# Selective-scan layer of a conv-attention hybrid: C rows by DMA broadcast, fp32 selection, Silu from its table, centring inside the matmul, and zero matmuls on TensorE

## Chip, cores and metric

One Trainium2 chip, eight cores, one launch. Each image of four is shared by two cores. The metric is the device time of the slowest core in microseconds (us), median of the runs: 1626.41 us before (3 runs, 1626.22 to 1642.85).

## What is computed

The input is four images of 96 channels and 64 x 64 pixels. Four layers follow each other. The change is in layer 0, which in short is:

```python
x_act = silu(gamma * (x - mean) / sqrt(var + EPS) + beta)        # per image and channel
h = windows_8x8(x_act)                                           # 64 windows, channels last
xz = _ln(h) @ in_proj_w;  xc, z = split(xz)                      # 192 channels each
xc = silu(depthwise_conv3x3(xc) + conv_b)
xs = stack([rows, columns, rows reversed, columns reversed])     # K = 4 directions, L = 64
dts, Bs, Cs = split(einsum(xs, x_proj_w))                        # ranks 6, N = 16, N = 16
delta = softplus(einsum(dts, dt_w) + dt_b)
# scan over L, per direction, channel and n of N:
h = h * exp(delta * A) + (delta * u) * B;   y = sum_n(h * C) + D * u
y = _ln(sum of the four directions) * silu(z)
x = x + alpha * unwindow(h + y @ out_proj_w)
```

Layer 1 is a sparse 25 x 25 depthwise convolution on four channels, layers 2 and 3 are linear attention and a quantised feed-forward on tokens. Their code is not touched.

## The kernel before

**Tiling.** `space_block` does layer 0, `token_block` the rest. A core takes the image in 8 chunks of 8 window-rows, 512 positions each (T = 512). A chunk has 32 steps: 4 directions k times 8 pairs n of the 16 state indices. 192 channels times 2 state indices are three tiles of 128 partitions.

**One step**, `main(c, s)` on each engine. ScalarE makes three `decay` tiles as exp(a * delta) (L579, two slots, one step ahead) and copies C from `c_bank` to `c_all` (L586, three slots). TensorE spreads one row of B over the partitions into `b_bank` (L411) and one of C into `c_bank` (L394). The rows are three bf16 parts of the fp32 projection (`parts`, `rows`), selected by 0/1 weights `sel_b`. VectorE multiplies `dd` by `b_bank` into `drive` (L748, two instructions) and scans (L761, two instructions, tiles a+b and c). GpSimd weights the states by C (L852). TensorE adds them over the state indices into `y_a` and `y_b` (L425), three steps later (LAG).

**Beside the steps** stand, by a table STEPS_OF that gives an engine, a piece of work and the steps behind which its parts are issued: `prep` of the next chunk (MEAN and VAR of the small norm, CONV_A and CONV_B, the projections RANK and PROJ, GATE_A and GATE_B), `dt` (six units of delta, 6 ScalarE and 4 GpSimd instructions each, then DMAs from `stage` to `dd`, L342) and `post` of the chunk before (JOIN, centring 0, variance 1, output 2). All share one PSUM bank, `work`. `take_bank` makes TensorE wait until the former reader of the bank is done. Each engine runs its queue strictly in this order. SP has an order of its own, written out by hand.

**What the change touches.** On VectorE: L766 subtracts the mean of the small norm, L780 takes the bf16 part off the projection, L786 and L787 subtract the mean of the large norm, L792 (two instructions) scales it, L797 adds alpha times the result to `image`. On ScalarE: L600 to L605 make the sigmoid as copy, exp, ln, exp. On GpSimd: L868, L877 and L884 multiply by the sigmoid, L890 makes the third bf16 part. On TensorE: L453 and L457 means of the small norm, L466 the taps, three a step in three steps; L485, L489 projections; L498 dt; L503 join; L509, L510 mean and L514, L515 variance of the large norm; L522 to L525 output.

**Order at the start.** `START` runs chunk 0's prep, two dt units, the gates and chunk 1's norm ahead of the first step.

Of the kernel before, what the change touches and what calls it, by code (L numbers as in the profile page):

```python
# [1 line left out]

# [40 lines left out]
CRING = 3  # L43
# [29 lines left out]
TAPS_OF = ((0, 1, 2), (3, 4, 5), (6, 7, 8))  # L73
# [23 lines left out]
    "gpsimd": {  # L97
        ("dt", 2): (1, 1, 2, 3), ("prep", CONV_A): (5, 5), ("dt", 3): (6, 6, 7, 8), ("dt", 4): (9, 9, 10, 11),
        ("post", 1): (12, 13), ("prep", CONV_B): (15, 15), ("dt", 5): (16, 16, 17, 18),
        ("prep", PROJ): (21,), ("dt", 0): (22, 22, 23, 24), ("dt", 1): (24, 24, 25, 26), ("prep", GATE_A): (27,),  # L100
        ("prep", GATE_B): (28,), ("prep", VAR): (30,),
# [3 lines left out]
                        key=lambda place: place[0]) for engine, places in STEPS_OF.items()}  # L105

# [4 lines left out]
def chunk_of(c, what, n):  # L111

    if what == "post":
        return c - 1
    if what == "dt":
        return c + 1 if n < 2 else c
    return c + 2 if n in (MEAN, VAR) else c + 1


def space_block(nc, d, image, chunks):  # L120

    with ExitStack() as ctx:
# [22 lines left out]
        alpha = sb("alpha", [C, 1])  # L145
# [7 lines left out]
        pre = sb("pre", [128, 2, T])  # L153
        sig = sb("sig", [128, 2, T])
# [4 lines left out]
        parts = sb("parts", [128, 3, T], BF16)  # L159
        rows = sb("rows", [96, K, T], BF16)  # L160
# [8 lines left out]
        yln = sb("yln", [128, T])  # L169
# [3 lines left out]
        rest = yln  # L173
        ysq = pre
# [24 lines left out]
        c_bank = ps("c_bank", [128, T])  # L199
# [9 lines left out]

        setup_pe, setup_dve, setup_act, setup_pool = sem("setup_pe"), sem("setup_dve"), sem("setup_act"), sem("setup_pool")  # L210
        prep_loaded, post_loaded, stored = sem("prep_loaded"), sem("post_loaded"), sem("stored")
        b_ready, c_ready, y_added = sem("b_ready"), sem("c_ready"), sem("y_added")
        decay_ready, c_copied = sem("decay_ready"), sem("c_copied")
        driven_ab, driven, scanned_ab, scanned = sem("driven_ab"), sem("driven"), sem("scanned_ab"), sem("scanned")
        weighted, joined = sem("weighted"), sem("joined")
        prep_full, prep_act, prep_dve, prep_pool = sem("prep_full"), sem("prep_act"), sem("prep_dve"), sem("prep_pool")
        dt_full, dt_act, dt_pool = sem("dt_full"), sem("dt_act"), sem("dt_pool")
        post_full, post_act, post_dve, post_pool = sem("post_full"), sem("post_act"), sem("post_dve"), sem("post_pool")
        unit_seen = sem("unit_seen")
        rows_copied = [sem(f"rows_copied{k}") for k in range(K)]  # L220
# [318 lines left out]
        def _(act):  # L539
# [16 lines left out]
            def main(c, s):  # L556
# [3 lines left out]
                if not (c or s):  # L560
                    decays(0, 0)
# [972 lines left out]
```

## Time and profile before

| what | value |
|---|---|
| time, median of 3 | 1626.41 us |
| profiled execution, own time | 1625.25 us |
| its span on the slowest core (7) | 1623.5 us; all cores 1615.9 to 1623.5 us |
| busy: TensorE, VectorE, ScalarE, GpSimd | 1218.7, 1416.4, 1006.0, 1267.0 us |
| granted TensorE clock, mean of core 7 | 0.790 of full |
| DMA | 65.72 MB, queue 1 holds 17.5% of the 16 engines |

Busy shares are means over stages with different limits. The loop over the steps lies between 81 and 1431 us, ahead of it is the setup, behind it the last chunk's output and the token layers. A row that groups instructions shows line, engine, operation, names, shapes and count, then busy time and mean ns of one, then the idle time of the engine just before them, and what ended it. The granted clock is a share of 2.4 GHz; 1.2 GHz is the other level.

### The profile page before, as it was taken

Reading aid. Unit: us, or ns where it says so; the run is one execution under the profiler, and the core shown is the slowest. Engines: PE = TensorE matmul, PEld = TensorE weight load, DVE = VectorE, ACT = ScalarE, POOL = GpSimd, SP = SyncE. Lnnn points to the kernel's source line nnn. Section 1 sums busy time; section 2 is a strip of 40 time slices with the busy share of each in tenths; the row PEclk is TensorE's granted clock in tenths of the full one; section 3 lists DMA queues with packets and bytes.
Section 4 is the critical chain, followed back from the end, with each engine's and each line's share of the span. In section 5 each row is a group of like instructions: output and inputs, shape, how many; then the busy total and the mean of one; then the engine's idle time right before and its main releaser. Section 6 shows DMA issues by size and latency. Waiting matters only on the chain. (4 is left out here: it accounts for less than half of the span.)

```text
span 1623.5 us, 12406 instructions; the slowest of 8 cores (1615.9 to 1623.5 us)
## 1 busy us (share of the span) xinstructions
PE 1218.7 (75%) x3330; PEld 327.2 (20%) x3330; DVE 1416.4 (87%) x1266; ACT 1006.0 (62%) x1703; POOL 1267.0 (78%) x573
## 2 busy tenths in 40 slices
PE   4677778877877787877877788778877676662986
PEld 1122112211221121211221122112211111110432
DVE  2199999999999999999999999999999999934374
ACT  3476667666566757675766666667676665422583
POOL 3289998989799989988898888998989888631352
PEclk9678768886888678877987788877886876765997
DMA  5212121212112212121121212121212121002000
GB/s 143 57 36 52 31 55 34 52 26 59 35 33 48 46 28 52 26 59 39 29 49 31 67 27 52 32 55 34 52 26 59 34 41 38 1 5 56 1 1 20
DMA packets 28544, 65.72 MB, mean 40 GB/s; under 512 B 7701, under 2 KB 12153, under 8 KB 28346
## 3 DMA queue, kind: packets, MB, share of 16 engines
q1 hardware_dynamic: 28474, 64.93, 17.5%
q8 instruction: 27, 0.44, 0.1%
q14 instruction: 43, 0.35, 0.1%
HBM read 8.81 MB, written 2.55 MB: 7 GB/s over the span
## 5 line engine op out<-in xcount | busy, mean ns | idle before, releaser
L852 POOL TENSOR_TENSOR hs<-hs,c_all 128x1536 f32<-128x1536 f32 x256 | 882.7, 3448 | 160.3 <-DVE hs L761 142.3
L761 DVE TENSOR_TENSOR_SCAN hs<-decay,drive 128x1024 f32<-128x1024 f32 (+1 forms) x512 | 866.6, 1731 | 0.8 <-ACT decay L579 0.8
L579 ACT ACTIVATE decay<-dd,a_neg 128x504 f32<-128x504 f32 x768 | 491.9, 703 | 309.4 <-DVE hs L761 309.0
L748 DVE TENSOR_TENSOR drive<-dd,b_bank 128x1024 f32<-128x1024 f32 (+1 forms) x512 | 461.0, 944 | 16.5 <-PE b_bank L411 16.0
L425 PE MATMUL y_a<-hs,fold 128*64 128x512 f32 x1024 | 356.2, 782 | 4.3 <-POOL hs L852 3.9
L411 PE MATMUL b_bank<-rows,sel_b 96*128 96x512 bf16 x256 | 119.4, 467 | 233.7 <-DVE drive L748 231.2
L425 PE MATMUL y_b<-hs,fold 128*64 128x512 f32 x512 | 186.1, 816 | 0.0
L394 PE MATMUL c_bank<-rows,sel_b 96*128 96x512 bf16 x256 | 117.7, 460 | 68.3 <-ACT c_all L586 65.5
L586 ACT ACTIVATE c_all<-c_bank 128x512 f32<-128x512 f32 x256 | 147.6, 576 | 16.8 <-PE c_bank L394 16.6
L466 PE MATMUL work<-pad,w_tap 97*128 97x512 f32 x270 | 155.2, 722 | 2.9 <-POOL pad L861 2.9
L411 PEld LDWEIGHTS b_bank<-rows,sel_b 96*128 96x128 bf16 x256 | 25.3, 99 | 525.8 <-DVE drive L748 452.9
L425 PEld LDWEIGHTS y_a<-hs,fold 128*64 128x64 f32 x1024 | 58.8, 157 | 119.7 <-issue 106.5
L466 PEld LDWEIGHTS work<-pad,w_tap 97*128 97x128 f32 x270 | 62.1, 231 | 65.3 <-issue 64.1
L425 PEld LDWEIGHTS y_b<-hs,fold 128*64 128x64 f32 x512 | 48.2, 181 | 110.6 <-issue 108.6
L498 PE MATMUL work<-dts,w_dt 32*128 32x512 f32 (+1 forms) x96 | 68.2, 797 | 2.7 <-DVE yln L780 1.5
L394 PEld LDWEIGHTS c_bank<-rows,sel_b 96*128 96x128 bf16 x256 | 25.9, 101 | 213.9 <-ACT c_all L586 144.3
L649 ACT ACTIVATE ex<-work 128x512 f32<-128x512 f32 x48 | 28.4, 592 | 58.8 <-PE work L498 32.8
L898 POOL TENSOR_TENSOR low<-low,ex 128x512 f32<-128x512 f32 x46 | 58.3, 1268 | 1.0
L906 POOL TENSOR_TENSOR stage<-stage,xs 128x512 f32<-128x512 f32 x46 | 58.7, 1275 | 0.0
L903 POOL TENSOR_TENSOR stage<-stage,low 128x512 f32<-128x512 f32 x46 | 58.5, 1272 | 0.0
L900 POOL TENSOR_TENSOR stage<-lg,stage 128x512 f32<-128x512 f32 x46 | 58.4, 1270 | 0.0
L1369 POOL TENSOR_TENSOR xa<-xa,tok_rs 96x512 f32<-96x512 f32 x16 | 20.7, 1297 | 44.3 <-ACT tok_rs L1298 44.3
(182 smaller groups left out, 1121.5 us busy)
## 6 DMA issues: line engine op xcount, KB each, us to landing
dd<-stage SPq DMA_DIRECT2D x192, 256.0 KB, 4.4
rows<-parts SPq DMA_DIRECT2D x96, 32.0 KB, 1.9
image<-in_x SPq DMA_DIRECT2D x4, 384.0 KB, 7.4
act_scratch<-hs SPq DMA_DIRECT2D x1, 1536.0 KB, 7.9
hact<-act_scratch SPq DMA_DIRECT2D x8, 192.0 KB, 2.6
hprep<-act_scratch SPq DMA_DIRECT2D x7, 192.0 KB, 2.4
strips<-field_scratch SPq DMA_DIRECT2D x4, 286.0 KB, 5.3
tokens_out<-tok_out SPq DMA_DIRECT2D x4, 192.0 KB, 2.2
```

What stands on the lines that cost most here:

```text
L394: pe.matmul(c_bank[:, :], sel_b[:, NPAIRS + n, :], rows[:, k, :], start=True, stop=True).then_inc(c_ready, 1)
L411: pe.matmul(b_bank[:, :], sel_b[:, n, :], rows[:, k, :], start=True, stop=True).then_inc(b_ready, 1)
L425: return pe.matmul(dst, fold[:, :], src, start=s < 1 + (t == TILES - 1), stop=t < TILES - 1 and s == NS - 1, skip_group_check=True)
L466: i = pe.matmul(bank[:, :], w_tap[:, t, m, :], pad[:, :, m // 3:m // 3 + PS, m % 3:m % 3 + PS], start=m == 0, stop=m == 8)
L498: pe.matmul(work[:, :], w_dt[ranks, v, :], dts[ranks, :], start=True, stop=True).then_inc(dt_full, 1)
L579: i = act.activation(dst[:, :, lo:hi], src[:, :, lo:hi], ACT.Exp, scale=a_neg[:, k, t, n:n + 1])
L586: act.activation(c_all[:, at(c, NS, s) % CRING, :], c_bank[:, :], ACT.Copy).then_inc(c_copied, 1)
L748: dve.tensor_tensor(drive[:, tiles, :], dd[:, place_no(c, k) % PLACES, tiles, 1, :], b_bank[:, :].rearrange("p (o t) -> p o t", o=1).broad ...
L761: dve.tensor_tensor_scan(dst, dec, drv, 0.0, ALU.mult, ALU.add).then_inc(scan_done, 1)
L852: pool.tensor_tensor(r, r, c_all[:, at(c, NS, s) % CRING, :].rearrange("p (o t) -> p o t", o=1).broadcast_to([128, TILES, T]), ALU.mult).t ...
L903: pool.tensor_tensor(tile[:, 0, :], tile[:, 0, :], low[:, n % 2, :], ALU.add).then_inc(dt_pool, 1)
L906: pool.tensor_tensor(tile[:, 1, :], tile[:, 0, :], xs[:, c % 2, 2 if kind else k % 2, :], ALU.mult).then_inc(dt_pool, 1)
```

## The change

Six edits in `space_block`:

1. **C rows by DMA.** The projection stays fp32 in `proj` (two slots). It is stored in HBM (`crow`), and for each step SP loads two rows, each repeated over 64 partitions, into `c_all` (four slots). `c_bank`, its matmul and ScalarE's copy are gone. SP follows a table of its own.
2. **B in fp32.** `sel` selects from 32 rows of fp32 (four passes) instead of 96 of bf16 (one pass). `parts`, `rows`, their DMAs, L780 and L890 are gone.
3. **Silu from its table** by ScalarE straight from PSUM, with a table load ahead and one behind.
4. **The convolutions' own bank** `spare` (the former `c_bank`), and taps in five parts.
5. **Centring in the matmul.** The weights are identity minus mean (`centre_c`, `centre_d`, `minus_d`). ScalarE squares and copies the centred data. The large norm's centring has two parts, one after the other in `work`.
6. **Output.** alpha is multiplied into `w_out` and `ident_alpha` once. TensorE adds `image` too, and ScalarE copies `work` to `image`.

And TensorE gets matmuls of zeros (`fill`) into `y_a`, a number for each step from `fills`.

```diff
-CRING = 3
+CRING = 4
-TAPS_OF = ((0, 1, 2), (3, 4, 5), (6, 7, 8))
+TAPS_OF = ((0, 1), (2, 3), (4, 5), (6,), (7, 8)), ((0, 1), (2,), (3, 4), (5, 6), (7, 8))
...
     "vector": {
-        ("dt", 0): (None,), ("dt", 1): (None,), ("post", 0): (6,), ("post", 1): (10,), ("prep", PROJ): (19,),
-        ("prep", MEAN): (26,), ("post", 2): (31,),
+        ("dt", 0): (None,), ("dt", 1): (None,), ("post", 1): (11,),
     },
...
+    "sync": {
+        ("late", 0): (3,), ("prep", MEAN): (4,), ("dt", 2): (7,), ("dt", 3): (12,), ("dt", 4): (15,), ("dt", 5): (22,),
+        ("prep", PROJ): (23,), ("dt", 0): (28,), ("dt", 1): (30,),
+    },
...
+OWN, KEEP, ROOM = 10.5, 19, 22
+PASSES = {("prep", RANK): 8, ("prep", PROJ): 8, ("post", 0): 8, ("post", 1): 8, ("post", 2): 16}
+def fills():
+    left, out = 0, []
+    for s in range(NS):
+        work = left + OWN + sum(passes(what, n, part) for step, what, n, part in PARTS["tensor"] if step == s)
+        out.append(max(0, math.ceil(KEEP - work)))
+        left = max(0, work - ROOM)
+    return out
...
+            def store_c(c):
+                sp.wait_ge(prep_act, at(c, PA, ACT_PROJ))
+                if c >= 2:
+                    sp.wait_ge(weighted, at(c - 2, NS, NS))
+                sp.dma_start(d["crow"][c % 2], proj[:, c % 2, :]).then_inc(crow_out, 16)
+            def load_c(c, s):
+                k, n = STEPS[s]
+                slot, turn = at(c, NS, s) % CRING, at(c, NS, s) // CRING
+                if turn:
+                    sp.wait_ge(weighted, at(c, NS, s - CRING + 1))
+                if s == 0:
+                    sp.wait_ge(crow_out, 16 * (c + 1))
+                for half in range(2):
+                    row = 32 * k + N + half * NPAIRS + n
+                    sp.dma_start(c_all[half * DB:(half + 1) * DB, slot, :],
+                                 d["crow"][c % 2, row:row + 1, :].broadcast_to([DB, T])).then_inc(c_loaded[slot], 16)
...
-                if s or c:
-                    pe.wait_ge(c_copied, at(c, NS, s))
-                pe.matmul(c_bank[:, :], sel_b[:, NPAIRS + n, :], rows[:, k, :], start=True, stop=True).then_inc(c_ready, 1)
+                if s > LAG or (c and s < LAG):
+                    fill(FILL[s - 1])
...
+                for _ in range(n):
+                    pe.matmul(y_a[:, :], nothing.broadcast_to([128, 128]), nothing.broadcast_to([128, T]), start=False, stop=False,
+                              skip_group_check=True)
...
-                pe.matmul(b_bank[:, :], sel_b[:, n, :], rows[:, k, :], start=True, stop=True).then_inc(b_ready, 1)
+                ranks = slice(32 * k, 32 * k + 32)
+                pe.matmul(b_bank[:, :], sel[ranks, n, :], proj[ranks, c % 2, :], start=True, stop=True).then_inc(b_ready, 1)
...
-                act.activation(pre[0:m, t, :], bank[0:m, :], ACT.Copy).then_inc(prep_act, 1)
-                act.activation(sig[0:m, t, :], bank[0:m, :], ACT.Exp, scale=-1.0).then_inc(prep_act, 1)
...
+                act.preload_act_table_set("silu_and_others")
+                if i < 2:
+                    by_rows, by_cols = (slice(0, DB), slice(DB, 128)) if t else (slice(0, 128), slice(0, 128))
+                    act.activation(xs[by_rows, c % 2, 2 * t, :], bank[by_rows, :], ACT.Silu).then_inc(prep_act, 1)
+                    act.activation(xs[by_cols, c % 2, 1 + t, :].rearrange("p (w j i) -> p w i j", w=NP, j=PS),
+                                   bank[by_cols, :].rearrange("p (w i j) -> p w i j", w=NP, i=PS), ACT.Silu).then_inc(prep_act, 1)
+                else:
+                    act.activation(gate[0:m, c % 2, t, :], bank[0:m, :], ACT.Silu).then_inc(prep_act, 1)
+                act.preload_act_table_set("natural_log_exp_and_others")
...
+                    act.activation(sq[:, :], work[0:C, :], ACT.Square).then_inc(prep_act, 1)
+                    act.activation(cent[:, :], work[0:C, :], ACT.Copy).then_inc(prep_act, 1)
...
+                    pe.matmul(work[:, :], centre_d[:, :], y[:, 0, :], start=True, stop=False)
+                    i = pe.matmul(work[:, :], minus_d[0:DB, :], y[0:DB, 1, :], start=False, stop=True)
+                elif n == 0:
+                    take_bank(post_act, at(c, QA, CENTRED))
+                    pe.matmul(work[0:DB, :], centre_d[0:DB, 0:DB], y[0:DB, 1, :], start=True, stop=False)
+                    i = pe.matmul(work[0:DB, :], minus_d[:, 0:DB], y[:, 0, :], start=False, stop=True)
...
+                    pe.matmul(work[0:C, :], ident[0:C, 0:C], image[:, c * T:(c + 1) * T], start=True, stop=False)
+                    pe.matmul(rows_first, ident_alpha[:, :], windows(hact[:, :]), start=False, stop=False)
```

TensorE's queue at the first steps of chunk 1, before (`c_bank` and `b_bank` are the two selections, `w_tap` the convolution, `fold` the sums over the state indices):

```order
L498 MATMUL work<-dts,w_dt 128x512
L394 MATMUL c_bank<-rows,sel_b 128x512
L425 MATMUL y_a<-hs,fold 64x8x8x8 x2
L411 MATMUL b_bank<-rows,sel_b 128x512
L466 MATMUL work<-pad,w_tap 128x512 x3
L394 MATMUL c_bank<-rows,sel_b 128x512
L425 MATMUL y_a<-hs,fold 64x8x8x8 x2
L425 MATMUL y_b<-hs,fold 64x8x8x8 x2
L411 MATMUL b_bank<-rows,sel_b 128x512
L466 MATMUL work<-pad,w_tap 128x512 x3
```

and the same place of the queue now:

```order
L533 MATMUL work<-dts,w_dt 128x512
L501 MATMUL spare<-pad,w_tap 128x512 x2
L458 MATMUL y_a<-hs,fold 64x8x8x8 x2
L444 MATMUL b_bank<-proj,sel 128x512
L501 MATMUL spare<-pad,w_tap 128x512 x2
L458 MATMUL y_a<-hs,fold 64x8x8x8 x2
L458 MATMUL y_b<-hs,fold 64x8x8x8 x2
L444 MATMUL b_bank<-proj,sel 128x512
L501 MATMUL spare<-pad,w_tap 128x512 x2
L458 MATMUL y_a<-hs,fold 64x512 x2
```

The taps start a step earlier, two between neighbouring `b_bank`, and the selection of C is gone from between them.

ScalarE's queue of chunk 1 around the first convolution's sigmoid or Silu and the dt unit of step 5, before (`ex` is the unit's first instruction):

```order
L579 ACTIVATE decay<-dd,a_neg 128x8x63 x3
L586 ACTIVATE c_all<-c_bank 128x512
L600 ACTIVATE pre<-work 128x512
L601 ACTIVATE sig<-work 128x512
L603 ACTIVATE sig<-sig 128x512
L605 ACTIVATE sig<-sig 128x512
L579 ACTIVATE decay<-dd,a_neg 128x8x63 x3
L586 ACTIVATE c_all<-c_bank 128x512
L649 ACTIVATE ex<-work 128x512
```

and now:

```order
L623 ACTIVATE decay<-dd,a_neg 128x8x63 x6
L635 ACT_TABLE_LOAD
L638 ACTIVATE xs<-spare 128x512
L639 ACTIVATE xs<-spare 128x8x8x8
L643 ACT_TABLE_LOAD
L685 ACTIVATE ex<-work 128x512
L686 ACTIVATE stage<-work 128x512
L688 ACTIVATE ex<-ex 128x512
L690 ACTIVATE low<-ex 128x512
L692 ACTIVATE lg<-low 128x512
L693 ACTIVATE low<-low 128x512
L623 ACTIVATE decay<-dd,a_neg 128x8x63 x6
```

The Silu has moved from behind step 4's decays to behind step 5's, into the same step as the dt unit.

## Rows read from the trace of the kernel before

**Rows 1.** The page, costliest groups: weighting, scans, drives, b_bank matmul.

```profile
L852 POOL TENSOR_TENSOR hs<-hs,c_all 128x1536 f32<-128x1536 f32 x256 | 882.7, 3448 | 160.3 <-DVE hs L761 142.3
L761 DVE TENSOR_TENSOR_SCAN hs<-decay,drive 128x1024 f32<-128x1024 f32 (+1 forms) x512 | 866.6, 1731 | 0.8 <-ACT decay L579 0.8
L748 DVE TENSOR_TENSOR drive<-dd,b_bank 128x1024 f32<-128x1024 f32 (+1 forms) x512 | 461.0, 944 | 16.5 <-PE b_bank L411 16.0
...
L411 PE MATMUL b_bank<-rows,sel_b 96*128 96x512 bf16 x256 | 119.4, 467 | 233.7 <-DVE drive L748 231.2
```

**Rows 2.** Stretches: length, busy PE, PEld, DVE, ACT, POOL, clock, DMA share.

```profile
81.00:1431.00 1350.00, 1047.14 (x2804) 261.78 (x2802) 1316.56 (x1072) 886.09 (x1516) 1186.99 (x510) 0.79 0.18 40
...
1540.00:1580.00 40.00, 34.77 (x139) 15.22 (x138) 31.82 (x56) 33.52 (x52) 21.13 (x19) 1.00 0.00 1
```

**Rows 3.** VectorE's timeline, chunk 3: start, length, line, what.

```profile
691.11 0.66 DVE L780 TENSOR_TENSOR yln<-work,parts 128x512 f32<-128x512 f32 x1
691.70 1.81 DVE L748 TENSOR_TENSOR drive<-dd,b_bank 128x1024 f32<-128x1024 f32 x2
...
696.73 1.79 DVE L748 TENSOR_TENSOR drive<-dd,b_bank 128x1024 f32<-128x1024 f32 x2
...
701.75 1.80 DVE L748 TENSOR_TENSOR drive<-dd,b_bank 128x1024 f32<-128x1024 f32 x2
```

**Rows 4.** Timeline of the start: the projection and the first drive.

```profile
53.24 1.94 PE L485 MATMUL c_bank<-xs,w_proj_a 128*32 128x512 f32 x8 [5.28 <-POOL xs L884]
...
81.30 1.83 DVE L748 TENSOR_TENSOR drive<-dd,b_bank 128x1024 f32<-128x1024 f32 x2 [3.36 <-PE b_bank L411]
```

**Rows 5.** Groups of VectorE between 81 and 1431 us.

```profile
L786 DVE TENSOR_TENSOR y<-y,work 128x512 f32<-128x512 f32 x7 | 4.8, 684 | 6.8 <-PE work L510 6.8
...
L766 DVE TENSOR_TENSOR hprep<-hprep,work 96x512 f32<-96x512 f32 x6 | 4.1, 683 | 12.4 <-PE work L453 12.4
```

**Rows 6.** Timeline of chunk 3: taps at both levels, a late drive, selections.

```profile
592.14 5.33 PE L466 MATMUL work<-pad,w_tap 97*128 97x512 f32 x6
...
601.92 1.83 DVE L748 TENSOR_TENSOR drive<-dd,b_bank 128x1024 f32<-128x1024 f32 x2 [1.92 <-PE b_bank L411]
...
605.88 2.74 PE L466 MATMUL work<-pad,w_tap 97*128 97x512 f32 x6
...
642.68 0.39 PE L411 MATMUL b_bank<-rows,sel_b 96*128 96x512 bf16 x1
...
642.90 0.38 PE L394 MATMUL c_bank<-rows,sel_b 96*128 96x512 bf16 x1
```

**Rows 7.** ScalarE's timeline: decays, first and last instruction of a dt unit.

```profile
614.74 1.91 ACT L579 ACTIVATE decay<-dd,a_neg 128x504 f32<-128x504 f32 x3
...
617.03 0.58 ACT L649 ACTIVATE ex<-work 128x512 f32<-128x512 f32 x1
...
619.85 0.61 ACT L657 ACTIVATE low<-low 128x512 f32<-128x512 f32 x1
```

**Rows 8.** Two stretches of 5 us, columns as in rows 2.

```profile
625.00:630.00 5.00, 2.47 (x10) 0.60 (x10) 5.00 (x5) 1.39 (x4) 4.40 (x4) 1.00 0.00 2
630.00:635.00 5.00, 3.55 (x6) 1.04 (x6) 5.00 (x5) 3.72 (x7) 4.65 (x3) 0.73 0.00 0
```

**Rows 9.** Timeline of the start: a table load and what follows it.

```profile
21.93 1.28 ACT L549 ACT_TABLE_LOAD   x1
...
23.22 0.28 ACT L551 ACTIVATE a_neg<-a_neg 128x96 f32<-128x96 f32 x1
```

**Rows 10.** TensorE's timeline behind the loop: end of mean, start of variance.

```profile
1441.97 2.07 PE L510 MATMUL work<-y,mean_d 64*128 64x512 f32 x2
...
1446.68 2.05 PE L514 MATMUL work<-pre,mean_d 128*128 128x512 f32 x2 [2.64 <-ACT pre L677]
```

**Rows 11.** DMA issues: count, KB each, median us to landing.

```profile
dd<-stage SPq DMA_DIRECT2D x192, 256.0 KB, 4.4
rows<-parts SPq DMA_DIRECT2D x96, 32.0 KB, 1.9
```

More of the change, by code:

```diff
@@ L1 @@
 from contextlib import ExitStack
+import math
 import numpy as np
@@ L111, in chunk_of @@
 def chunk_of(c, what, n):
-    if what == "post":
-        return c - 1
+    if what in ("post", "late"):
+        return c - 1 - (what == "late")
     if what == "dt":
@@ L198, in space_block @@
         b_bank = ps("b_bank", [128, T])
-        c_bank = ps("c_bank", [128, T])
+        spare = ps("spare", [128, T])
         drive = ps("drive", [128, TILES, T])
@@ L253, in bank_of @@
         def bank_of(c, n):
-            return c_bank if c == 0 and n in (CONV_B, RANK) else work
+            return spare if n == CONV_B or (n == CONV_A if c else n == RANK) else work
         def unit_ready(e, c, k):
@@ L260, in unit_ready, with run @@
                 e.wait_ge(copied[v], at(c, COPIES, COPIES))
-        def run(name, main, work_part):
+        def run(name, main, work_part, start=START):
             beside = PARTS[name]
-            for what, c, n in START:
+            for what, c, n in start:
                 for part in range(len(STEPS_OF[name].get((what, n), ()))):
@@ L403, in main, with fill @@
                     choose_b(c + 1, 0)
+            def fill(n):
+                nothing = zeros[:, 0:1]
+                for _ in range(n):
+                    pe.matmul(y_a[:, :], nothing.broadcast_to([128, 128]), nothing.broadcast_to([128, T]), start=False, stop=False,
+                              skip_group_check=True)
             def choose_b(c, s):
@@ L450, in prep @@
                 if n == MEAN:
-                    take_bank(prep_dve, at(c, PD, DVE_CENT))
+                    take_bank(prep_act, at(c, PA, ACT_CENT))
+                    if not c:
+                        pe.wait_ge(centres_set, 2)
                     pe.wait_ge(*((prep_loaded, 16 * c) if c else (acted_done, 1)))
-                    i = pe.matmul(work[0:C, :], mean_c[:, :], hprep[:, :] if c else acted[:, 0, :], start=True, stop=True)
+                    i = pe.matmul(work[0:C, :], centre_c[:, :], hprep[:, :] if c else acted[:, 0, :], start=True, stop=True)
                 elif n == VAR:
@@ L619, in prep @@
                     silu(c, n - CONV_A if n <= CONV_B else 2 + n - GATE_A)
[L620 removed]
+                elif n == PROJ:
                     act.wait_ge(prep_full, at(c, USES, PROJ + 1))
[L622 to L628 removed]
+                    if c >= 2:
+                        act.wait_ge(b_ready, at(c - 2, NS, NS))
+                        act.wait_ge(crow_out, 16 * (c - 1))
+                    act.activation(proj[:, c % 2, :], work[:, :], ACT.Copy).then_inc(prep_act, 1)
                 else:
@@ L782, in post @@
[L782 to L797 removed]
+            sum_skips()
@@ L826, in _ @@
         def _(pool):
+            pool.memset(zeros[:, :], 0.0).then_inc(zeros_set, 1)
             pool.memset(margin, 0.0).then_inc(cleared, 1)
@@ L1404, in layout @@
     twice = lambda a: np.concatenate([a[DA:], a[DA:]], 0)
-    sel_b = np.zeros((96, N, 128), mybir.dt.np(BF16))
-    for part in (0, 32, 64):
-        for r in range(N):
-            row = part + (r // NPAIRS) * N + r % NPAIRS
-            sel_b[row, r, :DB] = 1
-            sel_b[row + NPAIRS, r, DB:] = 1
+    sel = np.zeros((K, 32, NPAIRS, 128), np.float32)
+    for n in range(NPAIRS):
+        sel[:, n, n, :DB] = 1
+        sel[:, NPAIRS + n, n, DB:] = 1
+    sel = sel.reshape(128, NPAIRS, 128)
     proj = np.zeros((DN, K, 2, 32), np.float32)
```

311 lines of the change are left out of this document (114 added, 197 removed).

## Prediction

> **What bounds the kernel now.** I read the page first, for each engine's costliest groups, then the stretches, then VectorE's timeline and its waits, then the rows of the other engines at the places that the change touches. The scans and the drives are VectorE's largest groups, 866.6 and 461.0 us [rows 1]. From 81 to 1431 us VectorE is busy 1316.6 of 1350.0 us, TensorE 1047.1, GpSimd 1187.0, ScalarE 886.1 [rows 2]: that stretch is the loop of 8 chunks of 32 steps, 168.7 us a chunk. In a clean step one drive starts at 696.73 and the next at 701.75 us: 5.02 us, with no gap [rows 3]. 256 such steps are 1285 us, so 65 us of the loop are VectorE's other 48 instructions and its waits. Below they come to 29.8 and 32.6 us.
>
> **The change on VectorE.** Of the 48, 34 go: L786, L787, L780 and L797 seven times each (one row of the four stands there) and L766 six times [rows 5]. What one costs is the delay of the next drive: L780 starts at 691.11, the drive at 691.70, so 0.6 us [rows 3]. I take 0.62: 34 x 0.62 = **21.1 us off**. The two of L792 in each chunk stay.
> The waits in the loop are 12.4 us for the mean of the small norm (L766), 6.8 us for that of the large one (L786) [rows 5], 0.8 for decays and 16.0 us for b_bank [rows 1], of which 3.4 us is the first drive's [rows 4]. The first two wait in instructions that are gone: **19.2 us off**. The other 12.6 us for b_bank are seven waits of 1.2 to 2.0 us, five of them in a chunk's step 2, as at 601.92. There three taps of the convolution stand ahead of b_bank, and TensorE is at its lower level: three taps take 5.33 us, 1.78 each, against 2.74 us, 0.91 each, at the upper level [rows 6]. After the change two taps at most stand there, in five parts, and zero matmuls fill TensorE's pauses. b_bank itself becomes an fp32 matmul, 0.9 us at the upper level (and 2.07 at the lower, as L510 [rows 10]). Both fit beside the scans, 3.3 us of each step; what can delay it is only the queue ahead of it. If the clock stays at 2.4 GHz, that queue is short enough: **12.6 us off**.
>
> **TensorE's load.** I count fp32 matmuls of 512 columns in a chunk (narrow ones side by side count once): b_bank 32, y_a 32, y_b 16, skips 2, taps 18, projections 4, gates 2, dt 6, norms 2 + 4 + 2, join 1, image and output 4: 125. At 0.91 us that is 114 us. The 123 zero matmuls of a chunk (the table of fills, added up) are one bf16 pass each, and b_bank and c_bank in bf16 start 0.22 us apart [rows 6]: 27 us. Together 141 us at the upper level, for a VectorE chunk of 32 x 5.02 + 2 x 0.62 = 161.9 us: 87%.
> Does the clock hold? With TensorE busy 2.47 us of the stretch from 625 to 630 the next was granted 0.73 [rows 8]; with 34.8 of 40 us busy, also 87%, all of it was granted 1.00 [rows 2]. I take it as held. Those dense rows work on real data, though, and in another mix.
>
> **ScalarE.** It loses the 256 copies of c_bank and, by chunk, twelve sigmoid instructions and four copies. It gains six Silu activations, eight table loads and five instructions on centred data in a chunk. A table load takes 1.28 us, and the work behind it starts 1.29 us after it [rows 9]. The crowded step is 5, counted from scan 4's end: decays 1.93, load 1.29, two Silu 1.2, load 1.29, six of dt (617.03 to 620.46) 3.4, next decays 1.9 [rows 7]: 11.0 us. Scan 7 needs these at 2 x 5.02 + 1.7 = 11.7 us, so 0.7 us are to spare. The gate steps 24 and 25 cost 1.93 + 1.29 + 0.6 + 1.29 = 5.1 us each, a step each. For what I mis-time here and on TensorE I allow **4 us on** (0.5 a chunk), bounds 0 and 23.
> Here a rule speaks against the change. The Trainium skill, "ScalarE: Activation LUTs", section "What ACT_TABLE_LOAD costs", says that a switch of tables costs a load of about 1283 ns plus a drain of about 1380 ns. The trace agrees on the load and shows no drain [rows 9]. By the rule a switch would be 2.66 us; what time that gives is worked out as rival 2.
>
> **GpSimd and the DMAs.** GpSimd's weighting takes 3.45 us a step [rows 1], and seven products a chunk leave it. It was not the bound, so no gain and no loss. The copy of C out of PSUM becomes two DMAs a step, 128 KB each, from one HBM row. The trace shows none such. Nearest rows: 1.9 us for 32 KB, 4.4 us for 256 KB [rows 11], and I take 4.4. With four slots a load is asked for three GpSimd steps (15 us) ahead of its use, so within these bounds it is hidden. SP's queue now goes in one order with the steps; by my reading each copy of a unit is released in the GpSimd step that makes its data, so dd comes as early as before.
>
> **Start.** Ahead of the first drive (81.30) TensorE waits 5.28 us for the second convolution's Silu and its products [rows 4]; with one load and two Silu that is 2.6 us. Square and copy ahead of the variance cost 0.5 back, the removed split of the projection saves 0.7, then two gates pay table loads on the way to the first norm, 2.0 us, and b_bank is 1.4 us slower at the lower level. Sum 0.6, taken as **0**, bounds -3 and +3.
>
> **Tail.** Behind the last scan everything is serial. From the mean to the variance two subtractions and two squares take 2.64 us [rows 10]. Then: square and copy 1.25, two more matmuls up to 2.07 each, square and copy 1.25, at most 6.6, so up to 4 on; 3.4 if they overlap as before. The image's own matmul ends about 0.8 us behind the gates: together **4 us on**, bounds 2 and 6.
>
> **Sum.** Own time 1625.25 us (span 1623.5 and 1.75 around it; the median of the runs, 1626.41, is 0.1% above). -21.1 - 19.2 - 12.6 + 4 + 0 + 4 = -44.9: **1580 us**, and the same for the median. With all bounds favourable: 1625.25 - 52.9 - 3 + 2 = 1571. A measurement of this kernel can tell about 1% from no change.
>
> **Rivals.**
> 1. *Waits come back.* Only the 21.1 us of instructions are won, because scans, drives and L792 wait elsewhere: 1625.25 - 21.1 + 4 = 1608. For it: what fed VectorE's old waits must still be made, and ScalarE makes more of it now. Against: the makers wait for VectorE themselves, TensorE for 231.2 us ahead of b_bank [rows 1].
> 2. *A switch of tables costs 1.4 us more than its load.* Step 5 becomes 11.0 + 2 x 1.38 = 13.8 us, 2.1 late at scan 7; the gates 2 x 7.85 and decays 1.93 are 17.6 against 16.8, 0.8 late. 2.9 x 8 = 23 us in place of the 4: 1599. Against it: no gap around the load in rows 9, though nothing was under way there.
> 3. *The clock is not held (slower than before).* TensorE gets half as much work again: 141 us a chunk at the upper level, where 90 fp32 and 64 bf16 matmuls made 96. If the loop's mean grant stays at today's 0.79 [rows 2], 141 / 0.79 = 178.5 us a chunk against 168.7 now, b_bank is late at nearly every step, and the price is 8 x 9.8 + 4 = 82: 1707. It decides from a mean grant of 141 / 168.7 = 0.84 downwards; above 0.87 nothing is lost. The same count gives 96 / 0.79 = 122 us now, where the busy time is 131, so it may be 8% short: then it decides from 0.90, and 1707 becomes 1820. For it: a step at the lower level has 8 us of TensorE work in 5 us, zeros may not count as work, eight cores do this at once. Against: a TensorE that is late is busy throughout, and such a stretch was granted 1.00.
> The Trainium skill, "TensorE: Matmul & The Clock Gate", section "Seeing it yourself", says that with three or more cores of a die in dense matmuls on real data the clock goes to 13/16. At 0.8125 the same sum gives 173.5 us a chunk and 1668 us. By rows 2 the dense stretch on eight cores was granted 1.00.
> 4. *Loads of C come late.* With four slots a step is at least (load + 3.45) / 4, so a load of over 16.6 us slows the loop; with 17.6 us a step is 5.27, as now, and the kernel is at 1625. Against it: no DMA of the loop takes over 4.4 us.
>
> **How the numbers follow.** Forecast 0.68, rival 1 0.07, rival 2 0.08, rival 3 0.12, rival 4 0.05. Faster by over 1% (below 1609) are the forecast, rival 2 and most of rival 1: 0.81. Within 1%: most of rival 4 and the rest of rival 1, 0.06. Slower: rival 3 and the bad end of 4, 0.13. The range leaves out rivals 3 and 4. It starts at 1568, just under the favourable bounds, and ends at 1612, past rivals 1 and 2.
>
> **What would show it.** Right: VectorE waits under 8 us in the loop, drives 5.02 us apart, a loop near 1301 us, a granted clock above 0.95 in it, table loads of 1.28 us with no gap, a tail 3 to 5 us longer. Wrong: scans that wait for decays behind L643 or L693 (rivals 1 and 2); drives that wait for b_bank at a lower granted clock (rival 3); GpSimd waiting for a DMA into c_all (rival 4).

## The result, and the profile after

| | before | after |
|---|---|---|
| time, median | 1626.45 us | 1599.79 us |
| ratio, 95% interval | | 0.9834 [0.9816, 0.9851] |
| profiled execution, own time | 1625.25 us | 1597.98 us |
| span by core | 1615.9 to 1623.5 us | 1584.8 to 1596.2 us |
| mean granted clock, slowest core | 0.790 | 0.918 |
| first drive / end of the last scan | 81.30 / 1430.9 us | 79.90 / 1400.2 us |

The kernel is 27 us faster; 45 were forecast. Medians here and below are of all executions and ratios of the fast ones alone, since in some executions the cores of one die show a lower clock and the time is longer, as in one of the four of the changed kernel (1662.76 us). The page of the changed kernel, costliest groups, to be held against [rows 1]:

```profile
L869 POOL TENSOR_TENSOR hs<-hs,c_all 128x1536 f32<-128x1536 f32 x256 | 883.2, 3451 | 193.8 <-DVE hs L807 193.8
L807 DVE TENSOR_TENSOR_SCAN hs<-decay,drive 128x1024 f32<-128x1024 f32 (+1 forms) x512 | 867.0, 1733 | 0.1
...
L794 DVE TENSOR_TENSOR drive<-dd,b_bank 128x1024 f32<-128x1024 f32 (+1 forms) x512 | 460.4, 943 | 35.2 <-PE b_bank L444 35.2
L444 PE MATMUL b_bank<-proj,sel 32*128 32x512 f32 x512 | 300.2, 667 | 85.1 <-DVE drive L794 83.9
```

Scans and drives cost what they did. The scans wait 0.1 us, so no decay is late, and GpSimd waits for VectorE alone, never for a load of C. One wait has grown: drives wait 35.2 us for b_bank, 16.0 before.

VectorE's timeline of chunk 3 (start, length, line, what), as [rows 3]:

```profile
691.85 1.80 DVE L794 TENSOR_TENSOR drive<-dd,b_bank 128x1024 f32<-128x1024 f32 x2
...
696.87 1.80 DVE L794 TENSOR_TENSOR drive<-dd,b_bank 128x1024 f32<-128x1024 f32 x2
```

A clean step is 5.02 us still. Here is where the drives wait, the first seven of 17:

```profile
79.90 1.83 DVE L794 TENSOR_TENSOR drive<-dd,b_bank 128x1024 f32<-128x1024 f32 x2 [10.46 <-PE b_bank L444]
...
95.38 1.83 DVE L794 TENSOR_TENSOR drive<-dd,b_bank 128x1024 f32<-128x1024 f32 x2 [0.33 <-PE b_bank L444]
...
103.00 1.83 DVE L794 TENSOR_TENSOR drive<-dd,b_bank 128x1024 f32<-128x1024 f32 x2 [2.49 <-PE b_bank L444]
...
108.88 1.83 DVE L794 TENSOR_TENSOR drive<-dd,b_bank 128x1024 f32<-128x1024 f32 x2 [0.74 <-PE b_bank L444]
...
134.22 1.83 DVE L794 TENSOR_TENSOR drive<-dd,b_bank 128x1024 f32<-128x1024 f32 x2 [4.94 <-PE b_bank L444]
...
141.84 1.83 DVE L794 TENSOR_TENSOR drive<-dd,b_bank 128x1024 f32<-128x1024 f32 x2 [2.49 <-PE b_bank L444]
...
149.41 1.83 DVE L794 TENSOR_TENSOR drive<-dd,b_bank 128x1024 f32<-128x1024 f32 x2 [2.44 <-PE b_bank L444]
```

The first is no loss, since the drive starts 1.4 us earlier than before ([rows 4]). The other six are 13.4 us, all in chunk 0. Ten more, of 0.3 to 1.4 us, make 11.3 us in the other seven chunks. Together 24.7 us of the loop. Why there? Stretches of the same core (columns as in [rows 2]):

```profile
85.00:105.00 20.00, 20.00 (x25) 5.33 (x23) 17.18 (x16) 9.94 (x17) 18.33 (x8) 0.50 0.27 50
105.00:120.00 15.00, 13.48 (x44) 3.72 (x43) 14.26 (x11) 11.05 (x17) 8.06 (x4) 0.95 0.56 118
...
125.00:145.00 20.00, 20.00 (x28) 4.91 (x26) 12.57 (x11) 8.35 (x15) 14.80 (x7) 0.50 0.31 86
...
160.00:1400.00 1240.00, 1156.87 (x3691) 325.98 (x3687) 1228.68 (x986) 768.13 (x1200) 1068.79 (x435) 0.96 0.33 92
```

From 85 to 105 and from 125 to 145 us TensorE is busy all of the time, and is granted 0.50, its lower level of 1.2 GHz. From 160 us on it is granted 0.96, and over the whole loop 0.94. TensorE's queue in the first of the two stretches:

```profile
95.28 3.78 PE L501 MATMUL spare<-pad,w_tap 97*128 97x512 f32 x4
...
98.99 1.98 PE L458 MATMUL y_a<-hs,fold 128*64 128x512 f32 x4
...
100.89 2.07 PE L444 MATMUL b_bank<-proj,sel 32*128 32x512 f32 x2
```

Taps, sums and the fp32 selection of B take 7.6 us one behind the other, for a step of 5.02. The drive at 103.00 pays 2.49 us for that.

The same waits of all eight cores of this execution differ, though the program is one: between 90 and 160 us they are 4.1 us on core 0, 4.3 on core 4, 9.3 to 9.7 on five cores and 13.4 on core 2, which is the slowest core and so the metric. Core 0 waits 28.2 us in all and core 3 24.4.

**ScalarE and the tail.** ScalarE's timeline in chunk 3:

```profile
611.07 1.28 ACT L635 ACT_TABLE_LOAD   x1
612.37 0.60 ACT L638 ACTIVATE xs<-spare 128x512 f32<-128x512 f32 x1
612.86 1.10 ACT L639 ACTIVATE xs<-spare 128x512 f32<-128x512 f32 x1
613.98 1.28 ACT L643 ACT_TABLE_LOAD   x1
615.27 0.60 ACT L685 ACTIVATE ex<-work 128x512 f32<-128x512 f32 x1
```

No gap stands around a load in the loop either. Behind the loop, from the last scan's end to the first instruction of the token layers (L1148, L1159 before), it is 37.4 us (1400.2 to 1437.6) where it was 35.0.

### The profile page after: what moved, and what is told of

Same layout as the page of the kernel before. It is cut to its first block and busy times, and to the rows that moved or that the text cites. A ratio compares the mean times of both kernels' runs of the same rounds, so it can differ in the third digit from the quotient of the medians.

```text
span 1596.2 us, 14221 instructions; the slowest of 8 cores (1584.8 to 1596.2 us)
## 1 busy us (share of the span) xinstructions
PE 1410.0 (88%) x4366; PEld 414.3 (26%) x4366; DVE 1391.8 (87%) x1229; ACT 938.1 (59%) x1457; POOL 1197.4 (75%) x518
## 5 line engine op out<-in xcount | busy, mean ns | idle before, releaser
L794 DVE TENSOR_TENSOR drive<-dd,b_bank 128x1024 f32<-128x1024 f32 (+1 forms) x512 | 460.4, 943 | 35.2 <-PE b_bank L444 35.2
L444 PE MATMUL b_bank<-proj,sel 32*128 32x512 f32 x512 | 300.2, 667 | 85.1 <-DVE drive L794 83.9
L458 PE MATMUL y_a<-hs,fold 128*64 128x512 f32 x1024 | 293.0, 653 | 3.7 <-POOL hs L869 3.3
L434 PE MATMUL y_a<-zeros 128*128 128x512 bf16 x988 | 263.1, 398 | 0.0
L444 PEld LDWEIGHTS b_bank<-proj,sel 32*128 32x128 f32 x512 | 77.5, 189 | 311.8 <-DVE drive L794 252.9
L434 PEld LDWEIGHTS y_a<-zeros 128*128 128x128 bf16 x988 | 90.6, 101 | 232.0 <-issue 159.3
L501 PE MATMUL spare<-pad,w_tap 97*128 97x512 f32 x270 | 150.5, 681 | 0.0
L458 PE MATMUL y_b<-hs,fold 128*64 128x512 f32 x512 | 138.1, 619 | 0.0
L501 PEld LDWEIGHTS spare<-pad,w_tap 97*128 97x128 f32 x270 | 48.8, 202 | 93.4 <-issue 93.4
L458 PEld LDWEIGHTS y_b<-hs,fold 128*64 128x64 f32 x512 | 39.1, 146 | 83.1 <-issue 82.6
L533 PE MATMUL work<-dts,w_dt 32*128 32x512 f32 (+1 forms) x96 | 56.1, 665 | 2.1 <-ACT stage L686 1.2
L635 ACT ACT_TABLE_LOAD x32 | 41.1, 1283 | 23.2 <-PE work L501 12.3
```

The lines of the kernel that those rows point to most:

```text
L434: pe.matmul(y_a[:, :], nothing.broadcast_to([128, 128]), nothing.broadcast_to([128, T]), start=False, stop=False, skip_group_check=True)
L444: pe.matmul(b_bank[:, :], sel[ranks, n, :], proj[ranks, c % 2, :], start=True, stop=True).then_inc(b_ready, 1)
L458: return pe.matmul(dst, fold[:, :], src, start=s < 1 + (t == TILES - 1), stop=t < TILES - 1 and s == NS - 1, skip_group_check=True)
L501: i = pe.matmul(bank[:, :], w_tap[:, t, m, :], pad[:, :, m // 3:m // 3 + PS, m % 3:m % 3 + PS], start=m == 0, stop=m == 8)
L794: dve.tensor_tensor(drive[:, tiles, :], dd[:, place_no(c, k) % PLACES, tiles, 1, :], b_bank[:, :].rearrange("p (o t) -> p o t", o=1).broad ...
```

## Experiments

Medians, beside runs of the kernel before on the same chip (1626 to 1628 us). "Clock" is the mean granted clock of the slowest core of the profiled execution, and "waits" are VectorE's for b_bank on that core, the first drive's included.

| run | median, us | ratio, 95% interval | clock | waits, us |
|---|---|---|---|---|
| after | 1599.79 | 0.9834 [0.9816, 0.9851] | 0.918 | 35.2 |
| after_no_fills | 1658.05 | 1.0191 [1.0156, 1.0226] | 0.772 | 91.1 |
| before_fills | 1622.3 | 0.9945 [0.9916, 0.9974] | 0.932 | 20.7 |
| after_warm_start | 1596.63 | 0.9821 [0.9765, 0.9876] | 0.920 | 33.9 |
| after_more_fills | 1594.73 | 0.9792 [0.9766, 0.9818] | 0.941 | 27.5 |
| after_warm_more_fills | 1588.75 | 0.9752 [0.9720, 0.9784] | 0.952 | 23.2 |
| warm_first_step_sooner | 1594.35 | 0.9786 [0.9759, 0.9814] | 0.949 | 21.6 |
| after_b_high_halves | 1583.11 | 0.9711 [0.9669, 0.9753] | 0.934 | 14.0 |
| after_b_high_same_fills | 1582.75 | 0.9734 [0.9679, 0.9789] | 0.904 | 14.5 |
| after_all_high_halves | 1574.89 | 0.9676 [0.9649, 0.9703] | 0.960 | 9.2 |
| after_34_dve | 1677.8 | 1.0307 [1.0275, 1.0339] | 0.895 | 60.6 |
| after_34_bank | 1638.79 | 1.0059 [1.0035, 1.0084] | 0.913 | 52.5 |
| after_double_switches | 1712.84 | 1.0521 [1.0496, 1.0546] | 0.881 | 95.9 |

### Do the zero matmuls hold the clock, and what for?

```diff
-                for _ in range(n):
+                for _ in range(0):
```

> The changed kernel without its zero matmuls (all fills 0). Theory (the fills hold TensorE's clock): in the loop the granted clock falls from 0.93 towards 0.8, and VectorE's waits for b_bank grow from 24.7 us (without the first drive's) to over 60 us; time 1635 to 1700 us. Rival (the fills are only load in TensorE's queue): the waits shrink below 15 us and the time is 1585 to 1590 us. Second rival (neither): within 5 us of 1598.

1658.05 us: without them the clock is 0.77 and 42 drives wait 91.1 us. That the zero matmuls raise the clock, as the forecast assumed, is borne out, and they are worth 58 us here. The same matmuls in the kernel before, placed by the same rule:

```diff
+OWN, KEEP, ROOM = 8.5, 19, 22
...
+                if s > LAG or (c and s < LAG):
+                    fill(FILL[s - 1])
```

> The kernel before with the changed kernel's zero matmuls and the same rule for their number (OWN 8.5 for its lighter step), and no other edit. Theory (the clock alone was behind the waits for b_bank and part of those for the means): granted clock in the loop above 0.9 instead of 0.79, VectorE's waits in the loop fall from 35.2 us by 10 to 20 us, time 1606 to 1616 us. Rival (the fills delay b_bank and the means in TensorE's queue as much as the clock helps): 1622 to 1635 us.

1622.3 us, the rival's end: the clock rises from 0.79 to 0.93, and almost nothing is gained. VectorE did wait for TensorE in the kernel before, 31.8 us in the loop, but with the higher clock these waits only changed places and are still 29.3 us: hprep 5.0 (12.4 before), the large norm's mean 0.6 (6.8), b_bank 17.3 in seven waits of 1.4 to 2.9 us (12.6), and the projection's subtraction, which did not wait before, 6.4. TensorE's and VectorE's timelines at one of the seven:

```profile
380.64 0.61 PE L415 MATMUL c_bank<-rows,sel_b 96*128 96x512 bf16 x1 [3.41 <-ACT c_all L616]
381.04 3.19 PE L432 MATMUL y_a<-zeros 128*128 128x512 bf16 x7
...
386.07 0.61 PE L441 MATMUL b_bank<-rows,sel_b 96*128 96x512 bf16 x1
```

```profile
386.72 1.83 DVE L778 TENSOR_TENSOR drive<-dd,b_bank 128x1024 f32<-128x1024 f32 x2 [2.90 <-PE b_bank L441]
```

Seven zero matmuls, 3.19 us at the lower level, stand ahead of the b_bank that this drive waits for. So here the zero matmuls take back in the queue what the clock gives.

### Is it the clock at the start?

```diff
-                if s > LAG or (c and s < LAG):
+                if s < LAG and not c:
+                    fill(FILL[s - 1], True)
+                elif s != LAG:
                     fill(FILL[s - 1])
...
-            def fill(n):
+            def fill(n, first=False):
...
+                fill(WARM.pop((what, c, n), 0), True)
+            WARM = {("dt", 0, 0): 2, ("dt", 0, 1): 6, ("prep", 0, GATE_A): 5, ("prep", 0, GATE_B): 4, ("prep", 1, MEAN): 2}
```

> The changed kernel with 19 more zero matmuls in TensorE's pauses between the first dt unit and chunk 0's first step, and the table's fills also in chunk 0's steps 0 to 2. Theory (13.4 us of VectorE's waits lie in chunk 0's steps 3 to 13 because TensorE enters the loop at its lower level): these waits fall below 4 us, time 1585 to 1590 us. Rival (they come from too much TensorE work in those steps at either level): they stay at 13 us, and the time is 1598 or a little above for the added work.

1596.63 us, an interval that contains after's. The first drive is at 75.51 us in place of 79.90, but the granted clock is still 0.50 from 85 to 105, chunk 0 waits 10.5 us for b_bank, and the rest of the loop 16.4. On this core, the slowest, the rival is borne out. But on cores 0 and 5 of the same execution the clock from 75 to 105 us was 0.83, and there chunk 0 waited 2.9 us: where the higher level was reached the waits went, as the theory said, and it was not reached on every core. Then more zero matmuls in the whole loop:

```diff
-OWN, KEEP, ROOM = 10.5, 19, 22
+OWN, KEEP, ROOM = 10.5, 21, 22
```

> Part under test: whether more zero matmuls hold the clock in the rest of the loop. KEEP 21 in place of 19: up to two more zero matmuls behind a step. Theory (the single waits for b_bank from 275 us on, 11.3 us in all, follow a short fall of the granted clock behind a stretch in which TensorE was busy 3.4 to 4.1 of 5 us): these waits fall under 4 us, chunk 0 as it is, 1588 to 1594 us. Rival (TensorE is so full that more of them only delay the selection of B): 1598 to 1620 us.

1594.73 us, close above the theory's range, by another way than the theory's: the later waits are still 11.3 us, as sixteen short ones; chunk 0's are 5.8 us. Since chunk 0's waits differ by 9 us between cores of one execution, I don't credit that to the edit. Both together:

> Part under test: both together, KEEP 21 and the zero matmuls ahead of the first step and behind steps 0 to 2 of chunk 0 (as after_warm_start, 1596.63 us). Theory: the gains of both add up, 1583 to 1590 us. Rival (more zero matmuls delay B in chunk 0): 1596 to 1615 us.

1588.75 us: 11 us gained, at least the sum of the 3 and 5 us alone. From 75 to 105 us the clock is 0.83 on the slowest core and 0.83 to 0.94 on all eight (0.50 to 0.59 in after), and chunk 0 waits 1.9 us, with B still in fp32. Of the kernels that compute everything this is the fastest.

### Is it the four passes for B?

```diff
-                pe.matmul(b_bank[:, :], sel[ranks, n, :], proj[ranks, c % 2, :], start=True, stop=True)
+                pe.matmul(b_bank[:, :], sel[:, :, :].bitcast(BF16)[ranks, n, 1::2],
+                          proj[:, :, :].bitcast(BF16)[ranks, c % 2, 1::2], start=True, stop=True)
...
-OWN, KEEP, ROOM = 10.5, 19, 22
+OWN, KEEP, ROOM = 7.5, 19, 22
```

> Part under test: fp32 selection of B (four passes) on the path at the low clock. The matmul into b_bank reads the upper 16 bits of each number of proj and sel as bf16: one pass; it leaves out the lower half of B's mantissa. The planned own load of a step falls from 10.5 to 7.5 passes, so that zero matmuls fill the difference. Theory (the 24.7 us of waits for b_bank in the loop are a TensorE with more queued than it can do at 1.2 GHz, in chunk 0 above all): the waits fall under 8 us, the first drive starts 1 to 2 us earlier, 1575 to 1583 us. Rival (it is the clock and the order of the queue, not the four passes): 1592 to 1600 us.

1583.11 us. But the plan also gave it 89 zero matmuls a chunk more. So the same without the second hunk:

> Part under test: which half of after_b_high_halves (1583.11 us) did it, the three passes less for each B or the 89 zero matmuls more in a chunk (214 for 125) that the plan put in their place. B from the upper 16 bits, which leaves out the lower half of its mantissa, with the zero matmuls of after as they are. Theory (the passes: B stands in a shorter queue, in chunk 0 at 1.2 GHz above all, where no zero matmuls are put behind the first steps): the waits in chunk 0 stay under 5 us, 1578 to 1588 us. Rival (the zero matmuls, which hold the clock): with fewer columns on TensorE the clock falls more often, the mean clock under 0.90, 1590 to 1610 us.

1582.75 us, at a mean clock of 0.904, lower than after's 0.918. TensorE's queue at the place shown above:

```profile
96.89 0.60 PE L444 MATMUL b_bank<-proj,sel 32*128 32x512 bf16 x1
97.42 2.08 PE L501 MATMUL spare<-pad,w_tap 97*128 97x512 f32 x2
...
99.85 1.85 PE L458 MATMUL y_a<-hs,fold 128*64 128x512 f32 x4
...
102.49 0.40 PE L444 MATMUL b_bank<-proj,sel 32*128 32x512 bf16 x1
```

and its stretches over chunk 0's first steps:

```profile
75.00:105.00 30.00, 26.99 (x44) 7.41 (x44) 26.28 (x21) 17.01 (x29) 20.68 (x10) 0.56 0.26 72
...
120.00:145.00 25.00, 21.77 (x56) 6.08 (x56) 23.54 (x20) 12.44 (x21) 23.10 (x11) 0.82 0.40 86
```

With a low clock still, 0.56 in the first stretch, the queue is short enough: chunk 0 has one wait of 1.47 us where after has 13.4, and the loop 5.5 where it has 24.7. In the second stretch the clock is 0.82, where the slowest core of after had 0.50; but its core 3, at 0.80 there, still had two waits of 3.50 and 1.25 us. 19.2 us less in the loop and a first drive 1.9 us earlier are 21.1, against 18.4 us between the spans; the other 2.7 are not accounted for. The extra zero matmuls of after_b_high_halves raised its clock to 0.934 and changed nothing in the time. With all three edits:

> Part under test: whether the gains of after_b_high_halves (1583.11) and of after_warm_more_fills (1588.75) add up. Both edits together; B is selected from the upper 16 bits of proj, so the lower half of its mantissa is left out. Theory (both act on the same waits for b_bank, of which after_b_high_halves left 5 us in the loop and 9 us ahead of the first drive): 1574 to 1582 us. Rival (with a light TensorE more fills only delay): 1583 to 1592 us.

1574.89 us, the fastest of the study: its only waits for b_bank are the first drive's 7.07 us and one of 2.16.

### The 34 instructions of VectorE

34 additions stand where the removed ones stood, on constants, and nothing waits for them.

```diff
+                        dve.tensor_tensor(idle[:, :], sel[:, 0:4, :].rearrange("p a b -> p (a b)"),
+                                          sel[:, 4:8, :].rearrange("p a b -> p (a b)"), ALU.add).then_inc(idle_done, 1)
```

> The changed kernel with 34 VectorE instructions of 128x512 put back at the steps where the 34 stood, on constants into a scratch tile, so without any wait of theirs; the results are unused. Theory (each costs 0.62 us of VectorE's chain, the term of 21.1 us): 1615 to 1622 us. Rival (part of them fills waits for b_bank that are there anyway): some 5 us less, 1610 to 1614 us.

1677.8 us, 78 us slower than after, where both theories said 22 at most. VectorE's and GpSimd's timelines of that run:

```profile
468.62 4.52 DVE L844 TENSOR_TENSOR idle<-sel 128x512 bf16<-128x512 f32 x2
473.06 1.81 DVE L797 TENSOR_TENSOR drive<-dd,b_bank 128x1024 f32<-128x1024 f32 x2
```

```profile
468.77 3.81 POOL L878 TENSOR_TENSOR hs<-hs,c_all 128x1536 f32<-128x1536 f32 x1 [1.57 <-DVE hs L810]
472.55 1.71 POOL L896 TENSOR_TENSOR low<-low,ex 128x512 f32<-128x512 f32 x1
```

The first addition holds back GpSimd's product (3.81 us for 3.45), and the second ends only when that product has ended. The 34 took 0.66 to 3.82 us each, 53.2 us together. The removed instructions had one source in a bank. So the test was repeated with one source in a bank:

```diff
+                        dve.tensor_tensor(idle[:, :], b_bank[:, :], sel[:, 4:8, :].rearrange("p a b -> p (a b)"), ALU.add)
```

> Part under test: what 34 more VectorE instructions cost. As after_34_dve, but each of the 34 additions (128x512) reads the bank b_bank and one SBUF tile, as the removed ones read a bank, and stands right behind VectorE's wait for b_bank, ahead of the products. In after_34_dve, where both sources were in SBUF, one took 0.66 to 3.82 us, 1.57 in the mean. Theory (it is the source in SBUF that makes them long, GpSimd at work beside them): 0.62 to 0.70 us each, 21 to 24 us in all, and 0 to 10 us more of waits for b_bank: 1620 to 1635 us. Rival (any extra instruction in the loop costs over 2 us, since it puts the engines out of step): about 1675 us, as after_34_dve.

1638.79 us. One takes 670 ns, 22.8 us for the 34, which carries the forecast's term of 21.1:

```profile
L797 DVE TENSOR_TENSOR idle<-b_bank,sel 128x512 bf16<-128x512 f32 x34 | 22.8, 670 | 1.2 <-PE b_bank L445 0.5
```

Its span is 40.8 us above after's: 22.8 by the instructions and 17.3 by more waits for b_bank. Twelve of its 14 waits from 160 us on come in pairs, one pair a chunk (3.86 and 3.97 us at 471 and 480 us, 2.03 and 0.85 at 642 and 648). TensorE at the same b_bank of chunk 2, in after and in this run, and a stretch of this run:

```profile
457.92 1.12 PE L444 MATMUL b_bank<-proj,sel 32*128 32x512 f32 x2 [0.20 <-DVE drive L794]
```

```profile
459.16 1.12 PE L445 MATMUL b_bank<-proj,sel 32*128 32x512 f32 x2 [1.77 <-DVE drive L801]
```

```profile
460.00:475.00 15.00, 15.00 (x22) 3.34 (x21) 11.14 (x9) 7.42 (x13) 11.38 (x6) 0.52 0.27 51
```

With two additions ahead of this drive TensorE paused for 1.77 us in place of 0.20, and then was granted 0.52 for 15 us, busy throughout. The pause stands at 632 and 800 us too. This was seen in the trace, not tested by a run of its own.

The sources are what made the first version long: the Trainium skill, "SBUF — State Buffer", section "SBUF: two separate sides", says that a VectorE instruction with two SBUF sources and a GpSimd one that reads SBUF exclude each other for the whole instruction. By that rule, the two traces agree for these additions: 1566 ns in the mean against 670. The scans have two SBUF sources too, and they were not lengthened beside GpSimd's products: 2276 ns for 1024 columns in after and 2275 in after_34_dve.

### What a switch of tables costs

```diff
+                act.preload_act_table_set("silu_and_others")
+                act.preload_act_table_set("natural_log_exp_and_others")
                 act.preload_act_table_set("silu_and_others")
```

> Part under test: whether the 32 switches of ScalarE's table are hidden in the loop. Each Silu gets two more table loads ahead of it (64 more, 1.28 us each, 82 us of ScalarE in all). Theory (ScalarE has room: decay waited for VectorE, and VectorE never for a decay): the loop as it is; only the start grows, by up to 4 x 2.57 = 10 us, of which some lies beside TensorE's late gates: 1600 to 1612 us. Rival (a switch drains ScalarE, and the decays of the steps beside come late): over 1620 us.

1712.84 us: decays come late, as the rival said, but not by a drain. Each load is 1.28 us as before, with no gap between them. ScalarE has no room for two pairs a Silu: 21 scans wait 45.1 us for a decay (0.1 in after), and the drives wait 95.9 us. Its waits, and TensorE with one of those drives:

```profile
DVE drive L796 <- PE b_bank L444: 95.9, 35, 15.6
...
DVE hs L809 <- ACT decay L623: 45.1, 21, 2.7
```

```profile
500.80 2.07 PE L444 MATMUL b_bank<-proj,sel 32*128 32x512 f32 x2
...
502.91 1.23 DVE L796 TENSOR_TENSOR drive<-dd,b_bank 128x1024 f32<-128x1024 f32 x1 [6.03 <-PE b_bank L444]
```

At 500.80 TensorE works at the lower level. In the loop b_bank waits are 55.6 us more than in after and decay waits 45.0, and the first drive is 11.6 us later: 112 of the 116 us between the spans. The two loads added ahead of a Silu, 2.57 us, are near the two drains of rival 2, 2.76 us: had the drain been there, its price would have been of this size and not 23 us. So one pair is hidden, and a ScalarE that is late costs TensorE its clock as well; that last link was seen, not tested.

### The first step sooner

On after_warm_more_fills: TensorE selects the first B ahead of the gates and the second between the gates and the norm. ScalarE makes the first two steps' decays right behind the Silu of each gate, so not ahead of the gates as the expectation has it.

```diff
+                if (what, c, n) == ("dt", 0, 1):
+                    choose_b(0, 0)
+                if (what, c, n) == ("prep", 0, GATE_B):
+                    choose_b(0, 1)
...
+                    if c == 0 and n >= GATE_A:
+                        decays(0, n - GATE_A)
```

> Part under test: the 10.5 us wait of the first drive for b_bank. Base is after_warm_more_fills (1588.75). The first B row is selected and the first decays are made ahead of the gates of chunk 0 and of the small norm of chunk 1, the second ones between gates and norm. Theory (VectorE can do a step in that wait, and TensorE has the rest of its start queue done in time): the first drive starts 7 to 9 us earlier, some of it comes back as waits of the next two steps, 1582 to 1586 us. Rival (TensorE at 1.2 GHz is the bound of the start, so that every us saved at the first drive is a wait at the next ones): 1587 to 1592 us.

1594.35 us against 1588.75: no gain, on the rival's side and just above its range. VectorE's timeline:

```profile
75.38 1.83 DVE L804 TENSOR_TENSOR drive<-dd,b_bank 128x1024 f32<-128x1024 f32 x2 [7.00 <-DMA dd<-stage]
...
92.21 1.83 DVE L804 TENSOR_TENSOR drive<-dd,b_bank 128x1024 f32<-128x1024 f32 x2 [6.44 <-PE b_bank L445]
```

The first drive is only 2.5 us earlier, as the DMA of dd is late next; the third pays 6.44 us for the gates and the norm that now stand ahead of it.

## Why the prediction was right and wrong

The time lies in the range and on the forecast's side; the sum was 18 us too good (own time 1597.98 for 1580). That 1600 is inside is partly luck: the upper end, 1612, was drawn past the times of rivals 1 and 2, not by the term that missed. Three of the signs named for a right forecast missed: waits under 8 us in the loop (24.8), a loop near 1301 us (1320.3) and a clock above 0.95 in it (0.94).

- **VectorE's instructions, -21.1.** Right: a drive follows every 5.02 us, and 34 instructions of that kind put back take 22.8 us.
- **The waits of L766 and L786, -19.2.** Right in the trace: they are gone, and no scan waits for a decay. The loop is 1320.3 us where 1349.6 were; 256 x 5.02 + 14 x 0.62 + 24.7 of waits for b_bank are 1318.5.
- **b_bank, -12.6: the step that failed.** "If the clock stays at 2.4 GHz, that queue is short enough", with "I take it as held". The waits did not go to 0 but to 24.7 us in the loop, so the term should have been +12.1. The clock held for the most part (0.96 from 160 us on, against a break-even of 0.87 to 0.90), and I weighed TensorE by a mean over a chunk. In chunk 0 it starts at the lower level with fp32 selections of 2.07 us and two taps a step, 7.6 us of work in 5.02, and there "a TensorE that is late is busy throughout, and such a stretch was granted 1.00" is false: two stretches of 20 us, busy throughout, were granted 0.50. The row it leaned on [rows 2] was busy 34.77 of 40 us, not throughout, and the trace of the kernel before had a stretch that says otherwise, at the very taps of [rows 6] (columns as in [rows 2]):

```profile
592.00:597.00 5.00, 5.00 (x7) 1.92 (x7) 5.00 (x5) 3.97 (x7) 3.44 (x2) 0.50 0.00 0
```

after_b_high_same_fills shows the price of the four passes (17 us), and after_warm_more_fills that with the four passes a higher clock at the start also takes chunk 0's waits away (1.9 us for 13.4): it was the two together. after_no_fills shows the price of a clock that isn't held (58 us), the direction of rival 3.
- **The allowance, +4.** Not needed: no switch, no decay and no load of C was late. Rival 2's time of 1599 is the one measured, but not its cause. A drain of 1.38 us is in no row, and the scans waited 0.1 us for decays in all. By the Trainium skill, "ScalarE: Activation LUTs", section "What ACT_TABLE_LOAD costs", each switch has the drain of about 1380 ns, and the scans would have waited; the traces show 1.28 us a load in the loop too and nothing behind it, and the measurement decides.
- **Start, 0.** 1.4 us faster, inside its bounds.
- **Tail, +4.** +2.4, inside its bounds; the second half of the centring (1414.5 to 1418.4 us) runs after the first half's copies, as assumed.
- **Rival 1.** It came true in part: of the 31.8 us for which VectorE waited for TensorE in the loop before, 24.7 us stand there again, as waits of the drives. No scan and no L792 waits, and its sign, scans waiting for decays, is absent.
- **Rival 4.** Excluded by the trace: 128 KB of C land in 3.0 us in the median, and GpSimd waited for no DMA.

24.7 us for b_bank, less the 4, less 1.4 and 1.6 at both ends, are 17.7 of the 18.0 us between 1580 and the own time.

What stays open is why a TensorE that works without a pause is granted the lower level from 85 to 105 us, and why the slowest core has it again from 125 to 145 us, where the others were granted 0.76 to 0.84. More zero matmuls around chunk 0 went with a higher clock there, on two cores of after_warm_start and on all eight of after_warm_more_fills, but what decides it on a given core is not shown.

## What to carry to other kernels

Weigh an engine's queue by stage and by clock level, the first chunk above all, since the mean over a chunk hides a start in which one step holds 7.6 us of work for 5.02. A cheap pass (one bf16 pass for four fp32 ones) on the engine that must answer within each step is worth more than its share of busy time. Matmuls put in to raise the clock also stand in the queue: in the kernel before they raised it from 0.79 to 0.93 and saved 4 us, since b_bank stood behind them. An instruction put on the bound engine costs its own length and can cost nearly as much again (22.8 and 17.3 us for the 34), here where another engine's pause behind it grew and its clock fell.

## What the runs showed that was not expected

- A granted clock of 0.50 for 20 us with TensorE busy 20.00 of 20.00 us, on some cores of an execution and not on others at the same place.
- VectorE's addition of two SBUF tiles of 128x512 beside GpSimd: 1566 ns in the mean and 3.82 us at worst, against 670 ns with one source in a bank. The scans, with two SBUF tiles as well, kept their length.
- The Silu that writes in permuted order (L639) takes 1087 ns in the median; the same in straight order (L638) 591 ns.
- Eight cores with one program wait between 4.1 and 13.4 us at the same place, and the slowest sets the time.
